# Masking three of seven tile pairs in the POOL subtraction, in a top-k attention kernel on one core

### What does this kernel compute?

```python
def topk_sparse(logits, k):
    top_vals = jax.lax.top_k(logits, k)[0]
    kth = top_vals[..., -1:]
    masked = jnp.where(logits >= kth, logits, -jnp.inf)
    return jax.nn.softmax(masked, axis=-1)
...
Q = (q @ Wq + bq).reshape(B, L, N_HEADS, RANK).transpose(0, 2, 1, 3)
K = (k @ Wk + bk).reshape(B, S, N_HEADS, RANK).transpose(0, 2, 1, 3)
V = (v @ Wv + bv).reshape(B, S, N_HEADS, D_HEAD).transpose(0, 2, 1, 3)
scores = jnp.einsum('bhlr,bhsr->bhls', Q, K) / jnp.sqrt(jnp.float32(RANK))
scores = scores + pos_bias
attn = topk_sparse(scores, TOPK)
out = jnp.einsum('bhls,bhsd->bhld', attn, V)
```

### What was edited?

- Of the tile pairs, those with `t % 4 < 2` (tiles 0, 1, 4, 5, 8, 9, 12, 13) keep the penalty product, now with -1 in place of -32768. The other six tiles have none: VectorE writes `(score < threshold) + rowtop` in fp32 to `shifted`, and POOL subtracts the scores from it in place. The exponential then takes `scale` -128 in place of +128; the queries and the position bias are divided by 128 ahead.
- The penalty or mask of a pair is made one pair ahead, that of the next head's first pair at the end of the head before.
- Each tile is searched in three pieces of about 299 columns instead of four of 224, so a row has 336 candidates, not 448. The searches are spread over the head by a new plan, and the output is taken two tiles later.
- POOL waits for the threshold once a head and for free slots in kept pairs, for the mask in the others.
- The general threshold path, for a row with eight or more of its top values in one piece, keeps its pieces of 224 columns.

```diff
+NSUB = 3
 SUB = HW // 2
-NSUB = TW // SUB
+CUT = tuple(-(-TW * j // NSUB) for j in range(NSUB + 1))
...
-BIG = 32768.0
+SCALE = 128.0
...
+        def added(t):
+
+            return t % 4 < 2
...
             def shift_tile(hB, par, t):
                 m = hB * NT + t
-                pool.wait_ge(s_msk, m + 1)
-                pool.wait_ge(s_t1, m + 1)
-                pool.nop(nofuse=True)
-                nc.gpsimd.tensor_scalar(shifted[:, slot(par, t), :], scores2[:, par, t * TW:(t + 1) * TW], 1.0,
-                                        nbias[:, par:par + 1], ALU.mult, ALU.add).then_inc(s_y, 1)
+                dst, src = shifted[:, slot(par, t), :], scores2[:, par, t * TW:(t + 1) * TW]
+                if added(t):
+                    if t == 0:
+                        pool.wait_ge(s_thr, hB + 1)
+                    pool.wait_ge(s_t1, m + 1)
+                    pool.nop(nofuse=True)
+                    nc.gpsimd.tensor_scalar(dst, src, 1.0, nbias[:, par:par + 1], ALU.mult, ALU.add).then_inc(s_y, 1)
+                else:
+                    pool.wait_ge(s_msk, m + 1)
+                    pool.nop(nofuse=True)
+                    nc.gpsimd.tensor_tensor(out=dst, in0=dst, in1=src, op=ALU.subtract).then_inc(s_y, 1)
...
                     act.wait_ge(s_y, n - 2 * NT + 1)
+                    act.wait_ge(s_msk, n - 2 * NT + 1)
...
-                nc.scalar.activation(pt[:, t % 2, :], turned(t)[:, 0:TW], ACT.Exp).then_inc(s_e0, 1)
+                nc.scalar.activation(pt[:, t % 2, :], turned(t)[:, 0:TW], ACT.Exp,
+                                     scale=SCALE if added(t) else -SCALE).then_inc(s_e0, 1)
...
-                    nc.tensor.matmul(turned(t)[:, cols], shifted[:, n, cols], ident[:, :], is_transpose=True,
-                                     start=True, stop=False)
-                    last = nc.tensor.matmul(turned(t)[:, cols], pen[:, n, cols], ident_b[:, :], start=False,
-                                            stop=True)
+                    last = nc.tensor.matmul(turned(t)[:, cols], shifted[:, n, cols], ident[:, :], is_transpose=True,
+                                            start=True, stop=not added(t))
+                    if added(t):
+                        last = nc.tensor.matmul(turned(t)[:, cols], pen[:, n, cols], ident_b[:, :], start=False,
+                                                stop=True)
...
-                nc.vector.tensor_scalar(pen[:, n:n + 2, :].rearrange("p a n -> p (a n)"),
-                                        scores2[:, par, t * TW:(t + 2) * TW], thr[:, par:par + 1], -BIG, ALU.is_lt,
-                                        ALU.mult).then_inc(s_msk, 2)
+                src = scores2[:, par, t * TW:(t + 2) * TW]
+                if added(t):
+                    nc.vector.tensor_scalar(pen[:, n:n + 2, :].rearrange("p a n -> p (a n)"), src,
+                                            thr[:, par:par + 1], -1.0, ALU.is_lt, ALU.mult).then_inc(s_msk, 2)
+                else:
+                    nc.vector.tensor_scalar(shifted[:, n:n + 2, :].rearrange("p a n -> p (a n)"), src,
+                                            thr[:, par:par + 1], rowtop[:, par:par + 1], ALU.is_lt,
+                                            ALU.add).then_inc(s_msk, 2)
...
-                                  scores2[:, par, i * SUB:(i + 1) * SUB]).then_inc(s_max, 1)
+                                  scores2[:, par, (i // NSUB) * TW + CUT[i % NSUB]:(i // NSUB) * TW + CUT[i % NSUB + 1]])\
+                        .then_inc(s_max, 1)
...
+                    nc.vector.tensor_tensor(out=rowtop[:, par:par + 1], in0=rowmax[:, 0:1], in1=pcol,
+                                            op=ALU.subtract).then_inc(s_lk, 1)
...
+                    dve.sem_inc(s_thr, 1)
...
-                plan = (0, 4, 3, 4, 3, 4, 3, 4, 3, 5, 4, 5, 4, 6) if hB is not None else (0,) + (NSUB,) * (NT - 1)
+                plan = (0, 3, 2, 3, 2, 3, 2, 3, 3, 3, 3, 4, 4, 4) if hB is not None else (0,) + (NSUB,) * (NT - 1)
...
-                        if t % 2 == 0:
-                            penalty_pair(hB, par, t)
+                        if t % 2 == 0 and t + 2 < NT:
+                            penalty_pair(hB, par, t + 2)
...
-                    if hB is not None and t == 1:
+                    if hB is not None and t == 3:
                         take_output(hB, 1 - par)
...
+                    if hT is not None and t == NT - 2:
+                        penalty_pair(hT, 1 - par, 0)
```

More of the change, by code:

```diff
@@ L60 @@
 EPS = 1e-5
-LINKS = 11
+LINKS = 12
 VLOAD_T = 10
@@ L122, in perceiver_block @@
         nbias = sb("nbias", [P, 2])
+        rowtop = sb("rowtop", [P, 2])
         thr = sb("thr", [P, 2])
@@ L262, in perceiver_block @@
         s_lk = sem("threshold_chain")
+        s_thr = sem("threshold_ready")
         s_fl = sem("flag_ready")
@@ L1008, in take_queries @@
                 dve.wait_ge(s_bq, 32)
+                link(nc.vector.tensor_scalar(pos[:, :], pos[:, :], 1.0 / SCALE, None, ALU.mult))
                 dve.wait_ge(s_qm, 1)
@@ L1011, in take_queries @@
                     link(nc.vector.tensor_scalar(qf[:, g * P:(g + 1) * P], psO[:, g * P:(g + 1) * P], bq[:, g:g + 1],
-                                                 1.0 / math.sqrt(R), ALU.add, ALU.mult))
+                                                 1.0 / (SCALE * math.sqrt(R)), ALU.add, ALU.mult))
                 dve.sem_inc(s_qt, 1)
@@ L1138, in finish @@
                         dve.wait_ge(s_y, (hT - 1) * NT)
-                    assert step[0] == LINKS - 1, step[0]
+                    assert step[0] == LINKS - 2, step[0]
+                    nc.vector.tensor_tensor(out=rowtop[:, par:par + 1], in0=rowmax[:, 0:1], in1=pcol,
+                                            op=ALU.subtract).then_inc(s_lk, 1)
                     nc.vector.tensor_tensor(out=nbias[:, par:par + 1], in0=pcol, in1=rowmax[:, 0:1],
@@ L1173, in general_threshold @@
                 cnt[0] = 0
-                with dve.Fori(0, NT * NSUB) as i:
+                with dve.Fori(0, S_LEN // SUB) as i:
                     fold(scores2[:, par, bass.ds(i * SUB, SUB)])
```

### Where does the old version spend its time?

One profiled execution on the slowest core, in us unless ns is written; L12 is line 12 of the kernel. 1 busy time (PEld: TensorE's weight loads), 2 busy tenths in 40 slices (PEclk: granted clock), 3 DMA queues, 4 the chain that ended last, 5 costly groups with the idle time before them and its releaser, 6 DMA issues.

```text
span 962.5 us, 24825 instructions
## 1 busy us (share of the span) xinstructions
PE 835.0 (87%) x8596; PEld 666.3 (69%) x8596; DVE 666.6 (69%) x1569; ACT 502.3 (52%) x563; POOL 248.0 (26%) x239
## 2 busy tenths in 40 slices
PE   5999999998744699999899799899899999998347
PEld 4899999997522477677577577577677677777336
DVE  3555555554466788888788788688689788732675
ACT  3333333332344477777676676677677777543210
POOL 2000000000000244334344344344244344456300
PEclk9999999999855699999999999999899999999659
DMA  5789999999978356556456456466466564420000
GB/s 186 270 283 375 357 345 345 352 309 367 324 191 234 100 147 175 170 151 179 140 162 182 136 167 178 120 176 183 112 184 178 146 176 131 120 86 2 0 0 7
DMA packets 100469, 179.21 MB, mean 186 GB/s; under 512 B 14336, under 2 KB 61696, under 8 KB 100384
## 3 DMA queue, kind: packets, MB, share of 16 engines
q1 hardware_dynamic: 99040, 177.79, 59.3%
q10 hardware_dynamic: 1344, 0.14, 0.1%
HBM read 110.91 MB, written 66.98 MB: 185 GB/s over the span
## 4 chain that ended last, share of the span: by engine, by line
PE 78%; DVE 7%; issue 5%; ACT 4%; DMA 2%; SPq 2%; POOL 1%; DVEq 0%; POOLq 0%; ACTq 0%
PE psA L845 12%; PE psA L905 12%; PE psT L916 11%; PE psA L916 11%; PE psO L930 6%; PE psM L930 6%; PE psT L918 4%; PE psA L918 4%; ACT scores L777 3%; PE psO L862 3%; PE psM L862 3%; PE psT L834 2%; DMA scores<-in_ctx 2%; PE psA L391 1%; DVE pen L1077 1%
## 5 line engine op out<-in xcount | busy, mean ns | idle before, releaser
L687 POOL TENSOR_SCALAR shifted<-scores,nbias 128x896 f32<-128x896 f32 x224 | 226.0, 1020 | 649.0 <-DVE pen L1077 591.8
L1087 DVE MAX8 cand<-scores 128x8 f32<-128x224 f32 x896 | 291.2, 381 | 60.8 <-ACT scores L777 59.9
L777 ACT ACTIVATE scores<-psA 128x896 f32<-128x896 f32 x224 | 205.1, 916 | 57.2 <-PE psA L905 35.7
L905 PE MATMUL psA<-kring,qcur 96*128 96x448 f32 x448 | 160.4, 442 | 34.2 <-ACT scores L777 32.6
L916 PE MATMUL psT<-ident,shifted 128*128 128x128 f32 x784 | 154.0, 288 | 38.5 <-issue 35.3
L916 PEld LDWEIGHTS psT<-ident,shifted 128*128 128x128 f32 x784 | 112.2, 143 | 69.5 <-issue 58.0
L916 PE MATMUL psA<-ident,shifted 128*128 128x128 f32 x784 | 153.3, 287 | 0.0
L845 PE MATMUL psA<-ctx_split,wkv_split 128*128 128x448 f32 x672 | 150.1, 373 | 0.0
L784 ACT ACTIVATE pt<-psT 128x896 f32<-128x896 f32 x112 | 102.8, 918 | 88.8 <-PE psT L918 88.8
L784 ACT ACTIVATE pt<-psA 128x896 f32<-128x896 f32 x112 | 102.8, 918 | 81.5 <-PE psA L918 81.5
L1077 DVE TENSOR_SCALAR pen<-scores,thr 128x1792 bf16<-128x1792 f32 x112 | 129.3, 1155 | 21.2 <-PE psA L918 18.7
(11 more groups left out here) (131 smaller groups left out, 682.0 us busy)
## 6 DMA issues: line engine op xcount, KB each, us to landing
key_rows<-scores SPq DMA_DIRECT2D x56, 896.0 KB, 7.5
kring<-key_rows SPq DMA_DIRECT2D x224, 224.0 KB, 3.2
kring<-key_rows SPq DMA_DIRECT2D x224, 112.0 KB, 3.0
value_rows<-scores SPq DMA_DIRECT2D x14, 1024.0 KB, 7.9
vhead<-value_rows SPq DMA_DIRECT2D x16, 896.0 KB, 6.1
scores<-in_ctx SPq DMA_DIRECT2D x14, 896.0 KB, 10.5
w_tail<-in_L_attn_W_in SPq DMA_DIRECT2D x1, 1024.0 KB, 5.5
scores<-in_L_ffn_k SPq DMA_DIRECT2D x1, 1024.0 KB, 10.3
```

What stands on the lines that cost most here:

```text
L687: nc.gpsimd.tensor_scalar(shifted[:, slot(par, t), :], scores2[:, par, t * TW:(t + 1) * TW], 1.0, nbias[:, par:par + 1], ALU.mult, ALU.add ...
L777: nc.scalar.activation(scores2[:, par, t * TW:(t + 1) * TW].rearrange("p (a n) -> p a n", a=2), psA[0][:, :, 0:HW], ACT.Copy).then_inc(s_c ...
L905: last = nc.tensor.matmul(psA[0][:, a_, 0:HW], qcur[0:KR, par, :].bitcast(F32R), cols, start=True, stop=True)
L1087: nc.vector.max(cand[:, par, 8 * i:8 * i + 8], scores2[:, par, i * SUB:(i + 1) * SUB]).then_inc(s_max, 1)
```

### How fast was the old version?

| what | value |
|---|---|
| median of 3 runs | 962.8 us (961.99 to 963.32) |
| the profiled execution's own time | 964.3 us |
| its span | 962.5 us |
| busy share PE / DVE / ACT / POOL | 87% / 69% / 52% / 26% |
| 480 to 540 us, busy PE / DVE / ACT / POOL | 55.6 / 51.1 / 43.1 / 24.0 us |
| granted TensorE clock over the span | 0.931 of full speed |
| copies of scores (L777) between 480 and 720 us | 93, mean 915 ns |
| exponentials (L784), each | 918 ns |
| penalty of a pair (L1077), in 480 to 720 us | 1138 ns |
| one search MAX8 over 224 columns (L1087) | 381 ns, x896 |
| one scan of the candidates, 448 columns (L1111) | 611 ns |
| idle of POOL ahead of L687 in 480 to 720 us | 147.2 us, 119.0 of it until the penalty |

### What happened to the run time?

Run time went down by 4.1%.

The changed kernel takes 923.3 us (922.37 to 924.18) against 962.7 us beside it: a ratio of 0.9591, 95% interval 0.9574 to 0.9608.

A forecast was written before the change was run, and what follows sets the result against it. The prediction took TensorE to set the pace where the change acts. From 962.8 us it took 29 us for the products and 12 us for the masks a pair ahead, giving about 921 us, range 900 to 943 us.

The forecast's parts named there:

- The pace of TensorE and the price of a product: In the steady stage a tile takes 2.35 us of TensorE, a penalty product 0.06 us, a tile without products 1.95 us.
- The term for the products: On TensorE, 672 penalty products go, 39 us in all at 0.06 us each; 29 us of gain counted on.
- The term for the pair ahead: Masks made a pair ahead win back a quarter to a third of 45 us of TensorE stalls: 12 us.
- That the two terms add: The gains from fewer TensorE products, 29 us, and from masks a pair ahead, 12 us, are both subtracted from 962.8 us.
- VectorE slightly less busy and off the path: Searches going from 56 of 0.38 us to 42 of 0.46 us, and shorter candidate scans, leave VectorE slightly less busy.
- The slow side: Fused compare-and-add and competing POOL subtraction slow both engines; late masks stall TensorE over 0.6 us a tile: 975 us, slower 0.08.
- The subtraction on POOL: Six POOL subtractions a head, an estimated 1.8 us each for 896 columns; POOL stays at about 19 of 34 us.

### Why the time was forecast well and its terms were not

What makes the kernel 39 us faster is that the masks are made a pair ahead; most of what the products that left TensorE add to it comes only because of that. With the masks ahead and three searches, but every product kept, the kernel took 940.0 us, and the kernel before, run beside it, 963.6: 24 us gained. The subtraction in place of three pairs' products brought the other 17 us (ratio 0.9765 to 0.9591). With the subtraction and the three searches, but each mask at its own pair's step, it took 961.8 us: 2 us less than the kernel before, and 5 less than with the three searches alone. What stops the gain at 39 us is VectorE, 95 to 97% busy in the middle of the kernel: with its searches shortened the kernel took 894.9 us, with more products taken from TensorE 921.3.

**The pace of TensorE and the price of a product.** The prediction put a tile at 2.35 us of TensorE, a product at 0.06 us and a tile without its products at 1.95. These hold, the saving a little smaller. With all products kept and the masks ahead, exponentials start 2.36 us apart within a head; in the changed kernel the turn after a subtracted tile's starts 1.97 or 2.04 us later, the one after a kept tile's 2.35, so that a tile's seven products cost 0.3 to 0.4 us:

```profile
507.49 0.33 PE L931 MATMUL psT<-ident,shifted 128*128 128x128 f32 x1
...
509.84 0.33 PE L931 MATMUL psA<-ident,shifted 128*128 128x128 f32 x1
...
512.58 0.98 PE L931 MATMUL psT<-ident,shifted 128*128 128x128 f32 x7
...
514.55 0.98 PE L931 MATMUL psA<-ident,shifted 128*128 128x128 f32 x7
...
516.59 0.33 PE L931 MATMUL psT<-ident,shifted 128*128 128x128 f32 x1
```

The 2.74 us from the second row to the third hold a stall of 0.4 us: the third turn starts at 512.58, just after POOL's subtraction and the comparison ended, at about 512.4.

**The term for the products: 29 us forecast, 17 measured, too large by 12.** The saving was taken as if TensorE kept setting the pace. It did not: with the masks at their own pair's step the products brought 5 us, and with the masks ahead 17. With the last 896 products left out as well, 51 us of TensorE by the same price, the kernel took 921.3 us, 2 us less. With the searches cut from 299 to 200 columns, it took 894.9 us, 29 us less. The pace had gone to VectorE, and TensorE's saving ran into it.

**The term for the pair ahead: 12 us forecast, 24 measured with the searches, too small by 12.** The stalls before were put at 45 us from tile counts, and a quarter to a third of them at the late mask. It was about half: the 24 us. The three searches have no share in them, as they alone made the kernel 0.4% slower, 966.7 us. In the kernel before, the late mask stood behind the copy of an output for which VectorE had waited 0.41 us:

```profile
504.82 0.29 DVE L1182 COPY outT<-psO 128x128 f32 x1 [0.41 <-PE psO L930]
...
505.56 1.14 DVE L1077 TENSOR_SCALAR pen<-scores,thr 128x1792 bf16<-128x1792 f32 x1
```

POOL started at 506.89, after that penalty, and TensorE stood 1.0 us. The changed kernel also takes this output two tiles later. No run has that alone, so its share in the 24 us is not shown; it can't be the cause of the whole 39, as the kernel with each mask at its own pair's step took the output as late and needed 961.8 us. The two misses cancel, and so the sum of 41 us met the 39 measured: the number was met by luck. A sum that comes out right doesn't show that its terms do.

**That the two terms add.** The forecast subtracted both from the time before as if they were independent. They are not: the subtraction has 2.1 us of POOL between mask and turn, and with the mask at its own pair's step TensorE stood 1.20 us for it at such a pair, three times the 0.4 us that a tile's products cost. Only a mask made early hides it.

**VectorE slightly less busy and off the path.** The prediction expected this from fewer searches and shorter scans. This step failed. The searches came out as estimated (453 ns for 0.46 us), and its scans of the candidates fell from 0.61 to 0.49 us. But the penalty of a kept pair went from 1155 to 2069 ns, 0.91 us in each of 64, 58 us that no row of the kernel before contained, and the busy time rose from 667 to 695 us. The cause is POOL running beside it. When POOL's instructions covered half the columns, the penalty took 1167 ns and the kernel 889.5 us. In the kernel before, the two did not meet between 480 and 720 us, since POOL waited for the penalty. The Trainium skill, "SBUF — State Buffer", section "Who interferes with whom", calls the ports that VectorE and GpSimd share an exclusive lock. By that section of the Trainium skill, a VectorE instruction in a two-port mode contends with a GpSimd instruction, one with two SBUF inputs with a GpSimd instruction that reads SBUF, and whichever comes second waits for the whole of the other. The trace agrees, in length and in kind: the penalty ended 0.96 us after POOL's instruction did, the one-column comparison of two tensors took 1.22 us beside the subtraction, 0.41 beside POOL's shorter instruction in the kernel before and 0.14 with POOL idle, and the searches (453 ns beside a busy POOL, 457 beside POOL at half length) were not touched.

**The slow side.** The prediction named this competition, but as a road to 975 us by late masks, over 0.6 us a tile. The two figures don't fit together: 0.6 us in each of the 224 tiles would be some 90 us more than the 0.2 us of before, and so a time above 1000 us. The competition came another way: as time of VectorE, which had 15 to 19% of idle time to lose in the middle and lost most of it.

**The subtraction on POOL.** Estimated at 1.8 us from a bf16 instruction over 2048 columns, it took 2.11. The Trainium skill, "GPSIMD Engine Reference", section "8. Key points", says that VectorE is structurally about twice as fast for elementwise work; no run here has this subtraction on VectorE. POOL was busy for two thirds of the middle, and its length counts through what it holds up more than through its own share.

What stays open: how much of the 34 us that POOL at half length won is the collision and how much the shorter way from mask to turn. Both were changed together, and TensorE was then busy for 118.3 of the 120 us from 480 us on, so that its own pace bounds what either could show (length; busy us of PE, PEld, VectorE, ScalarE and POOL; granted clock, DMA share, GB/s):

```profile
480.00:600.00 120.00, 118.25 (x1456) 86.40 (x1446) 106.57 (x259) 95.54 (x111) 56.87 (x54) 1.00 0.67 185
```

### What carries over to other kernels?

When a change takes a wait away between two engines, ask what the wait kept apart: here VectorE's penalty and POOL's pass over the scores had not overlapped in the middle of the kernel, so the profile before priced each at its undisturbed length. A small instruction can give the warning: the one-column comparison took 0.41 us before, and 0.14 when POOL was idle. Saving on the engine that sets the pace is worth only the distance to the next one, and that distance must be counted with the next engine's work as it will be after the change. A long step moved to a slack engine needs its input that much earlier, or it stalls the engine that it was to relieve.

### What did the runs show of the hardware?

- A VectorE tensor-scalar over 1792 fp32 columns with bf16 output and a POOL instruction exclude each other for whole instructions. The one that starts second is shown as busy for longer: the penalty 2.59 us in place of 1.15, or POOL's tile 1.97 us in place of 1.01 when the penalty was first. Idle time shows nothing of it.
- The comparison of two tensors of a single column is held as well: 0.14 us with POOL idle, 0.41 and 1.22 us when it started inside a POOL instruction of 1.0 or 2.1 us.
- The eight-maxima search is not held: 453 ns over 299 columns with POOL busy for two thirds of the middle of the kernel, 460 with POOL busy for two fifths of it; it took 381 ns over 224 columns and 351 over 200.
- POOL's fp32 subtraction of two tensors took 2.1 us for 896 columns, its tensor-scalar 1.0 us, each 2.3 and 1.1 ns a column.
